# Reordering the last chunk's router and the sixth shared Silu at the end of a decoder layer's query phase

## The chip, the cores and the metric

One core of one Trainium2 chip runs the whole program. The metric is the device time of one execution in microseconds; lower is better. A time given for a kernel is the median of several executions.

## The reference

One decoder layer on x of shape (4, 1024, 256), float32, with a context of 77 rows for each of the 4 sequences. Three sublayers, each with a residual and a layer norm ahead of it:

```
x = x + linear_attention(layernorm(x))          # 16 heads of 16, 64 exponential features
x = x + cross_attention(layernorm(x), ctx)      # softmax over 77 context rows
x = x + mixture(layernorm(x))

def mixture(x):                                  # 4096 tokens
    shared = (silu(x @ sg.T) * (x @ su.T)) @ sd.T          # 704 wide
    shared = shared * sigmoid(x @ shared_gate.T)
    probs  = softmax(x @ gate_w.T)                         # 16 experts
    rw, sel = top_k(probs, 2);  rw = rw / rw.sum()
    return sum over the 2 chosen experts of rw * expert(x) + shared
```

## The kernel before, in words

The 4096 tokens are held as 32 tiles of 128 tokens, worked on in 8 chunks of 4 tiles (512 tokens). The kernel is written engine by engine, each engine's instructions in a fixed order, with semaphores between them: nothing schedules at run time, so where a call stands in an engine's list is when it is issued at the earliest.

There are four phases. The first makes keys, values and queries. The second, the query phase, takes chunk after chunk through both attentions and the third layer norm, in a software pipeline. The last is the mixture: the shared network, the routing (two choices of each token, counts for each expert, a slot for each token), the scatter of token rows into slots, the expert blocks, and the sum of their rows. The shared network runs over the same 8 chunks as units u = 0 to 7, each cut into 6 pieces f = 0 to 5 of the 704 inner rows (five of 128, the last of 64). A piece is: `gate_up(u, f)` on TensorE (PE), `silu(u, f)` on ScalarE (ACT), `hid(u, f)` on VectorE (DVE), which multiplies Silu and the other half, and `down(u, f)` on PE, which adds into the banks pO. Units 0 to 2 use plain float32 matmuls.

The change is at the seam of phases two and three. The last three chunks drain through the pipeline, and the pieces of unit 0 stand between their steps as filling. The steps of the last chunk (`last` = 7) that matter here, in the order of their data:

- `value_out(last)` (PE), `second_residual(last)` (DVE, lines L1480, L1365 and L1369), the reciprocal deviation on GpSimd (POOL, L461), `third_norm(last)` (DVE, L1375), which writes the normed tokens.
- `t3(last)` (PE, L1021) transposes them into the banks pT0 and pT1, `copy_x3(last)` (ACT, L643) copies both out, `router(last, pT[1])` (PE, 16 narrow matmuls of 32 columns) makes the logits, `copy_lt` (ACT, L656), `logits_t` (PE, L1098) turns them, and `logits` (DVE, L1533) stores them.
- then the routing of all 4096 tokens: `less_max` (DVE, L1648 and L1649), the exponential of the shared gate (ACT, L729) and of the logits (ACT, L730), and `gates_and_probabilities` (DVE, L1654 to L1658).

Silu and the exponential need different tables on ACT, and a switch is an ACT_TABLE_LOAD.

The waits that set the order here: `gate_up(u, f)` and `silu(u, f)` wait until `hid` of two pieces earlier is done; `hid(u, f)` waits until `down` of three pieces earlier is done, since it writes the buffer that this one read; `down(u, f)` waits for `hid(u, f)`; `router` waits for both copies of `copy_x3`; `shared_out(0)` (DVE, L1600), which adds unit 0 to the residual, waits for `down(0, 5)`. On DVE `shared_out(0)` stands ahead of `hid(1, 0)` and of the routing's next stages, which alternate with `hid(1, 0)` to `hid(1, 5)`. The routing's end, the slots, releases 64 scatters on POOL (L544); their end releases the expert blocks' first load on the SP queue (L420). All matmuls but transposes are recorded under the helper's line L816.

Of the kernel before, what the change touches and what calls it, by code (L numbers as in the profile page):

```python
# [9 lines left out]
ALU = mybir.AluOpType  # L10
ACT = mybir.ActivationFunctionType
AX_X = mybir.AxisListType.X
# [52 lines left out]
def wait(eng, sem, value):  # L65

    if not (isinstance(value, int) and value <= 0):
        eng.wait_ge(sem, value)


def decoder_layer(nc, x, ctxT, wqT, bq, wkT, bk, wvT, bv, woT, bo, orfT,
# [5 lines left out]
    with ExitStack() as ctx:  # L77
# [3 lines left out]
        def sem(name):  # L81
            return ctx.enter_context(nc.semaphore(name))

        def bank(name):
            return ctx.enter_context(nc.psum_tensor(name, [P, 512], F32))
# [150 lines left out]
        TMP = [ARENA[:, 4096 + 512 * i:4608 + 512 * i] for i in range(5)]  # L236
# [16 lines left out]
        pT = [bank("pT0"), bank("pT1")]  # L253
# [62 lines left out]
        rt_a = sem("rt_a")  # L316
# [18 lines left out]
        def apart(eng):  # L335

            eng.sem_inc(passed, 1)
# [222 lines left out]
        def _(act):  # L560
# [78 lines left out]
            def copy_x3(f):  # L639
                wait(act, x3t_save, 16 * f)  # L640
                for h in range(KD):
                    act.wait_ge(t3_ps, 2 * f + h + 1)
                    act.copy(X3T[:, h, :], pT[h][:, :]).then_inc(t3_a, 1)  # L643
# [9 lines left out]
            def copy_lt(f, bank):  # L653
                act.wait_ge(lt_ps, f + 1)
                wait(act, r_ps, f)
                act.copy(LGT, bank[:, 0:P]).then_inc(lt_ev, 1)  # L656
# [45 lines left out]
            def silu(u, f):  # L702
                i = NF * u + f
                act.wait_ge(g_ps, i + 1)
                wait(act, h_rdy, i - 1)

                act.activation(SIL[f % 2][P - SF[f]:P, :], pK[f % 2][0:SF[f], :], ACT.Silu).then_inc(silu_rdy, 1)  # L707

            last = CH - 1
# [11 lines left out]
            copy_p(last)  # L721
            silu(0, 2)
            silu(0, 3)
            copy_x3(last)
            silu(0, 4)
            copy_lt(last, pT[1])

            act.wait_ge(probe_max, 1)
            act.activation(SIG[:, :], LOG[:, :, E], ACT.Exp, scale=-1.0).then_inc(rt_a, 1)  # L729
            act.activation(TMP[1], TMP[0], ACT.Exp).then_inc(rt_a, 1)  # L730
            silu(0, 5)

            act.wait_ge(o_ps, 2 * CH)
            for f in range(NF):
# [79 lines left out]
        def _(pe):  # L814
            def mm(out_, lhsT, rhs, start=True, stop=True, **kw):
                return pe.matmul(out_, lhsT, rhs, start=start, stop=stop, **kw)  # L816
# [7 lines left out]
            def project(dst, w, src, m):  # L824

                for k in range(KD):
                    last = mm(dst[:, 0:src[k].shape[-1]], w[:, k, m * P:m * P + P], src[k], start=(k == 0), stop=(k == KD - 1))
                return last
# [189 lines left out]
            def transpose_chunk(src, ps):  # L1018
                for h in range(KD):
                    for j in range(TPC):  # L1020
                        last = pe.transpose(pT[h][:, j * P:j * P + P], src[:, j, h * P:h * P + P], IDENT[:, :])  # L1021
                    last.then_inc(ps, 1)
# [60 lines left out]
            def t3(f):  # L1083
                pe.wait_ge(ln[2][4], TPC * (f + 1))
                pe.wait_ge(x1, min(2 * f + 6, 2 * CH))
                transpose_chunk(XN3C, t3_ps)

            def router(f, bank):
                pe.wait_ge(t3_a, 2 * f + 2)
                for k in range(KD):  # L1090
                    for j in range(TPC):
                        last = mm(bank[EP * j:EP * j + EP, 0:P], GW[:, k, :], X3T[:, k, j * P:j * P + P],
                                  start=(k == 0), stop=(k == KD - 1), skip_group_check=True, tile_position=(0, EP * j))
                last.then_inc(lt_ps, 1)

            def logits_t(f, bank):
                pe.wait_ge(lt_ev, f + 1)
                pe.transpose(bank[:, P:2 * P], LGT, IDENT[:, :]).then_inc(r_ps, 1)  # L1098
# [57 lines left out]
            def gate_up(u, f):  # L1156
                i = NF * u + f
                wait(pe, h_rdy, i - 1)
                src = [XT[:, k, bass.ds(u * CT, CT)] for k in range(KD)]
                if f == NF - 1:  # L1160
                    project(pK[f % 2], SGU, src, 0).then_inc(g_ps, 1)
                else:
                    project(pK[f % 2], SG, src, f).then_inc(g_ps, 1)
                    project(pF[f % 2], SU, src, f).then_inc(u_ps, 1)

            def down(u, f):
                i = NF * u + f
                pe.wait_ge(h_rdy, i + 1)
                if f == 0:
                    wait(pe, s_res, TPC * u)  # L1170
                for j in range(TPC):

                    last = mm(pO[j // 2][:, D * (j % 2):D * (j % 2) + D], HT[f % 3][0:SF[f], j * P:j * P + P], SD[0:SF[f], f, :],
                              start=(f == 0 and j % 2 == 0), stop=(f == NF - 1 and j % 2 == 1), skip_group_check=True)
                last.then_inc(d_ps, 1)
# [58 lines left out]
            last = CH - 1  # L1234
# [34 lines left out]
            value_out(last)  # L1269
            gate_up(0, 4)  # L1270
            pe.wait_ge(x2, 2 * CH)
            for f in range(3):
                down(0, f)
            t3(last)
            down(0, 3)
            gate_up(0, 5)
            router(last, pT[1])
            down(0, 4)
            logits_t(last, pT[1])
            pe.wait_ge(x3t_save, 16 * 2)  # L1280
            gate_up(1, 0)
            down(0, 5)
# [77 lines left out]
        def _(dve):  # L1360
# [10 lines left out]
            def normalize(c, n, dst):  # L1371
                mv, rs = lnbuf[n][1], lnbuf[n][3]
                dve.wait_ge(ln[n][3], c + 1)
                for j in range(TPC):
                    dve.tensor_scalar(dst(j), X[:, TPC * c + j, :], mv[:, j, 0:1], rs[:, j:j + 1],  # L1375
                                      ALU.subtract, ALU.mult).then_inc(ln[n][4], 1)
# [99 lines left out]
            def residual(c, banks, ps, done):  # L1476
                for i in range(2):
                    dve.wait_ge(ps, 2 * c + i + 1)
                    xc = X[:, TPC * c + 2 * i:TPC * c + 2 * i + 2, :]
                    dve.tensor_tensor(xc, banks[i][:, :].rearrange("p (j d) -> p j d", j=2), xc, ALU.add).then_inc(done, 1)  # L1480
# [33 lines left out]
            def third_norm(e):  # L1514

                dve.wait_ge(t3_ps, 2 * e)
                dve.wait_ge(xn3_save, 16 * e)
                normalize(e, 2, lambda j: XN3C[:, j, :])

            def second_residual(f):  # L1520
                residual(f, pO, o_ps, x2)
                dve.wait_ge(x2, 2 * f + 2)
                apart(dve)
                stats(f, 2)
# [59 lines left out]
            def hid(u, f):  # L1584
                i = NF * u + f
                up = pF[f % 2]
                if f < NF - 1:
                    dve.wait_ge(u_ps, (NF - 1) * u + f + 1)
                else:
                    up = pK[f % 2]  # L1590
                dve.wait_ge(silu_rdy, i + 1)
                wait(dve, d_ps, i - 2)
                dve.tensor_tensor(HT[f % 3][0:SF[f], :], SIL[f % 2][P - SF[f]:P, :], up[P - SF[f]:P, :], ALU.mult).then_inc(h_rdy, 1)  # L1593
# [37 lines left out]
            def step(ins):  # L1631

                steps[0] += 1
                ins.then_inc(rt, 1)
                dve.wait_ge(rt, steps[0])

            def te(i):
                return TMP[i].rearrange("p (t e) -> p t e", e=E)

            def over_e(a):  # L1640
                return a[:, :, None].to_broadcast((P, T, E))

            MX, SUM, RSUM, M1, M2, PK1, PK2 = (SMALL[:, i, :] for i in range(7))
# [6 lines left out]

            def gates_and_probabilities():

                dve.wait_ge(rt_a, 2)
                step(dve.tensor_scalar(SIG[:, :], SIG[:, :], 1.0, None, ALU.add))  # L1654
                step(dve.reciprocal(SIG[:, :], SIG[:, :]))
                step(dve.tensor_reduce(SUM, te(1), AX_X, ALU.add))
                step(dve.reciprocal(RSUM, SUM))
                step(dve.tensor_tensor(te(2), te(1), over_e(RSUM), ALU.mult))  # L1658

            def first_choice():  # L1660

# [72 lines left out]
            last = CH - 1  # L1734
# [14 lines left out]
            logits(last - 1, pF[1])  # L1749
            hid(0, 2)  # L1750
            second_residual(last)
            third_norm(last)
            hid(0, 3)
            hid(0, 4)
            dve.wait_ge(ld_late, 16 * NLATE)
            logits(last, pT[1])
            less_max()
            hid(0, 5)
            gates_and_probabilities()
            shared_out(0)  # L1760
            for f, stage in enumerate((first_choice, second_choice, weights, running_counts, first_slots, slots)):
# [132 lines left out]
```

## Time and profile before

| | |
|---|---|
| median of 3 runs | 691.88 us (690.84 to 692.21) |
| profiled execution, its time | 689.56 us |
| profiled execution, its span | 687.5 us |
| PE busy in the span | 650.5 us (95%) |
| DVE busy | 404.5 us (59%) |
| ACT busy | 283.8 us (41%) |
| POOL busy | 234.5 us (34%) |
| mean granted TensorE clock | 0.995 of full speed |

Times in the trace are microseconds from the start of the span. The seam that the change touches lies at 345 to 372 us. The timeline gives each instruction's own start and duration; neighbours on PE overlap there by some 0.15 us, because matmuls are pipelined. The chain of waits cuts these overlaps away, so its pieces can be added.

### The profile page before, as it was taken

The numbers are of one execution on the slowest core, as the hardware profiler recorded it, in microseconds if no ns is written. First come the engines' busy times: TensorE is split into PE (matmuls) and PEld (weight loads), VectorE is DVE, ScalarE is ACT, GpSimd is POOL, SyncE is SP. The second block draws the span as 40 slices with busy tenths as digits, with TensorE's granted clock in tenths as the row PEclk, the third lists the DMA queues.
The fourth block names the chain that finished last, engine by engine and source line by source line (L and its number), as shares of the span: only waits on it lengthen the run. The fifth ranks groups of instructions, "written<-read, shape, count | busy, mean of one in ns | idle before, by whom it ended". The sixth has DMA issues, their size and how long they took to land.

```text
span 687.5 us, 15539 instructions
## 1 busy us (share of the span) xinstructions
PE 650.5 (95%) x6046; PEld 480.4 (70%) x6047; DVE 404.5 (59%) x898; ACT 283.8 (41%) x540; POOL 234.5 (34%) x245
## 2 busy tenths in 40 slices
PE   2999999989999999999998999999999999999986
PEld 2888888855566666657665556888867676766866
DVE  4655456335687867766536883543555565553677
ACT  2344444456555565532324221332334444444311
POOL 4222224000104452231000047777206565566050
PEclk9999999999999999999999999999999999999998
DMA  7941111100301100111110019522315454542863
GB/s 255 357 170 46 43 43 43 43 4 1 128 1 63 62 28 34 62 62 62 62 39 24 0 43 372 200 101 100 109 33 165 144 162 146 162 146 83 344 246 154
DMA packets 41600, 74.64 MB, mean 109 GB/s; under 512 B 6416, under 2 KB 29904, under 8 KB 40528
## 3 DMA queue, kind: packets, MB, share of 16 engines
q1 hardware_dynamic: 34048, 55.76, 23.2%
q0 software_dynamic: 6528, 17.90, 7.2%
q8 instruction: 32, 0.52, 0.3%
q10 hardware_dynamic: 976, 0.33, 0.2%
q14 instruction: 16, 0.13, 0.1%
HBM read 33.91 MB, written 31.67 MB: 95 GB/s over the span
## 4 chain that ended last, share of the span: by engine, by line
PE 80%; DVE 11%; issue 3%; DMA 2%; ACT 2%; POOL 1%; ACTq 0%; DVEq 0%; POOLq 0%; SPq 0%
PE pO L816 26%; PE pK L816 19%; PE pF L816 16%; PE pT L816 11%; PE pT L1298 2%; PE pT L1021 2%; DVE X L1837 2%; DMA BQK<-in_bq 1%; PE pT L836 1%; PE pF L1319 1%; DVE ln_st L1365 1%; DVE ARENA L1375 1%; DMA XN<-rows_y 1%; DVE WQO L1622 1%; DVE ARENA L1468 1%
## 5 line engine op out<-in xcount | busy, mean ns | idle before, releaser
L544 POOL DMA_INDIRECT slots_x<-XN,SLOT x64 | 66.2, 1034 | 68.4 <-DVE SLOT L1722 49.2
L459 POOL TENSOR_SCALAR ln_ve<-ln_mv 128x4 f32<-128x4 f32 x24 | 5.7, 238 | 231.0 <-DVE ln_mv L1369 230.2
L816 PE MATMUL pO<-SPLIT 128*128 128x256 f32 (+2 forms) x456 | 74.6, 311 | 2.7 <-DVE SPLIT L1393 1.4
L816 PE MATMUL pT<-SPLIT 128*128 128x256 f32 (+1 forms) x480 | 74.9, 308 | 0.0
L816 PEld LDWEIGHTS pT<-SPLIT 128*128 128x128 f32 x480 | 65.4, 191 | 10.5 <-issue 5.3
L816 PEld LDWEIGHTS pO<-SPLIT 128*128 128x128 f32 (+1 forms) x456 | 64.6, 191 | 10.3 <-DVE SPLIT L1626 2.1
L816 PE MATMUL pK<-ARENA,XN 128*64 x288 | 65.9, 382 | 2.1 <-DVE XN L1785 1.3
L551 POOL DMA_INDIRECT rows_y<-KVN,DEST x36 | 37.3, 1035 | 52.0 <-ACT KVN L795 43.0
L707 ACT ACTIVATE WQO<-pK 128x512 f32<-128x512 f32 (+1 forms) x48 | 28.3, 595 | 63.7 <-PE pK L816 62.8
L816 PEld LDWEIGHTS pK<-ARENA,XN 128*64 128x64 f32 x288 | 38.0, 137 | 23.2 <-issue 6.3
L816 PE MATMUL pK<-SPLIT 128*128 128x512 f32 x180 | 47.3, 398 | 3.2 <-DVE WQO L1622 2.2
L751 ACT CAST SPLIT<-WQO 128x512 fp32r<-128x512 f32 (+1 forms) x30 | 18.6, 621 | 64.2 <-DVE WQO L1622 64.2
L551 POOL DMA_INDIRECT rows_y<-XT,DEST x36 | 37.2, 1034 | 22.0 <-ACT XT L795 13.5
L816 PEld LDWEIGHTS pK<-SPLIT 128*128 128x128 f32 x180 | 32.2, 189 | 10.4 <-DVE WQO L1622 2.4
L1793 DVE TENSOR_TENSOR XN<-XN,pK 128x256 f32<-128x256 f32 x36 | 15.2, 421 | 41.3 <-ACT XN L787 41.3
L816 PE MATMUL pF<-SPLIT 128*128 128x512 f32 x150 | 38.2, 390 | 0.0
L1365 DVE BATCH_NORM_STATS2 ln_st<-X 128x6 f32<-128x256 f32 (+1 forms) x96 | 33.7, 413 | 6.6 <-DMA X<-in_x 4.5
L787 ACT ACTIVATE XN<-pK 128x256 f32<-128x256 f32 x36 | 13.8, 384 | 55.1 <-PE pK L816 55.1
L816 PE MATMUL pO<-SD,KVN 128*128 128x256 f32 (+1 forms) x144 | 34.2, 382 | 2.0 <-DVE KVN L1593 2.0
L816 PEld LDWEIGHTS pO<-SD,KVN 128*128 128x128 f32 (+1 forms) x144 | 26.8, 189 | 12.7 <-issue 6.1
L816 PE MATMUL pO<-XN 128*32 128x65 f32 (+1 forms) x1096 | 35.2, 232 | 0.0
L816 PE MATMUL pO<-ARENA,XN 128*64 x144 | 34.1, 379 | 0.9 <-DVE XN L1789 0.9
(238 smaller groups left out, 1506.9 us busy)
## 6 DMA issues: line engine op xcount, KB each, us to landing
slots_x<-ARENA SPq DMA_DIRECT2D x13, 720.0 KB, 6.7
XN<-slots_x SPq DMA_DIRECT2D x18, 520.0 KB, 3.7
X<-in_x SPq DMA_DIRECT2D x8, 512.0 KB, 6.5
XN<-ARENA SPq DMA_DIRECT2D x8, 512.0 KB, 3.3
XT<-ARENA SPq DMA_DIRECT2D x8, 512.0 KB, 3.1
ARENA<-in_wgu SPq DMA_DIRECT2D x2, 2048.0 KB, 14.3
XN<-rows_y SPq DMA_DIRECT2D x4, 1024.0 KB, 8.0
ARENA<-rows_y SPq DMA_DIRECT2D x4, 1024.0 KB, 16.5
```

Of the source, the lines that this page charges most:

```text
L544: pool.indirect_dma_start(pairs_x, bass.IndirectOffsetOnAxis(ap=SLOT[:, j, t:t + 1], axis=0), XN3T[:, t, 2 * j:2 * j + D + 2], None).then_ ...
L551: pool.indirect_dma_start(rows_y, bass.IndirectOffsetOnAxis(ap=DEST[:, n % 4, i:i + 1], axis=0), YE[n % 2][i], None).then_inc(ye_out[n % 2 ...
L707: act.activation(SIL[f % 2][P - SF[f]:P, :], pK[f % 2][0:SF[f], :], ACT.Silu).then_inc(silu_rdy, 1)
L751: act.copy(r32(HTH[f % 3][0:SF[f], :]), SIL[f % 2][0:SF[f], :]).then_inc(h_hi, 1)
L787: act.activation(ESIL[:, 2 * q:2 * q + 2, :], pK[q].rearrange("p (b d) -> p b d", b=2)[:, :, 0:FF], ACT.Silu).then_inc(e_silu, 1)
L816: return pe.matmul(out_, lhsT, rhs, start=start, stop=stop, **kw)
L836: last = pe.transpose(pT[h][:, j * P:j * P + P], XN[:, j, h * P:h * P + P], IDENT[:, :])
L1021: last = pe.transpose(pT[h][:, j * P:j * P + P], src[:, j, h * P:h * P + P], IDENT[:, :])
L1298: last = pe.transpose(pT[i // 2][:, D * (i % 2) + h * P:D * (i % 2) + h * P + P], XE[:, w, i, 2 + h * P:2 + h * P + P], IDENT[:, :])
L1365: dve.bn_stats(st[:, j, :], X[:, TPC * c + j, :]).then_inc(ln[n][0], 1)
L1793: dve.tensor_tensor(HEM[:, 2 * q:2 * q + 2, :], ESIL[:, 2 * q:2 * q + 2, :], pK[q].rearrange("p (b d) -> p b d", b=2)[:, :, FF:2 * FF], AL ...
L1837: dve.tensor_tensor(xc, xc, YG[c][:, :, w, :], ALU.add).then_inc(comb1 if w == 0 and c < CH - CP else comb, 1)
```

## The change

The calls are put in another order on three engines; none is added or removed. On PE `t3(last)` and `router(last)` come earlier among the `down` pieces, and `down(0, 3)` and `down(0, 4)` later. On ACT `silu(0, 4)` comes ahead of `copy_x3(last)`, and `silu(0, 5)` ahead of the routing's two exponentials, which also swap places. On DVE `hid(0, 3)` comes ahead of `third_norm(last)`, and the softmax steps of `gates_and_probabilities` ahead of its sigmoid steps, with a wait for the first exponential alone.

```diff
@@ scalar
             silu(0, 2)
             silu(0, 3)
+            silu(0, 4)
             copy_x3(last)
-            silu(0, 4)
             copy_lt(last, pT[1])
+            silu(0, 5)
 
             act.wait_ge(probe_max, 1)
+            act.activation(TMP[1], TMP[0], ACT.Exp).then_inc(rt_a, 1)
             act.activation(SIG[:, :], LOG[:, :, E], ACT.Exp, scale=-1.0).then_inc(rt_a, 1)
-            act.activation(TMP[1], TMP[0], ACT.Exp).then_inc(rt_a, 1)
-            silu(0, 5)
@@ tensor
             value_out(last)
             gate_up(0, 4)
             pe.wait_ge(x2, 2 * CH)
-            for f in range(3):
-                down(0, f)
+            down(0, 0)
+            down(0, 1)
             t3(last)
+            down(0, 2)
+            router(last, pT[1])
+            gate_up(0, 5)
+            logits_t(last, pT[1])
             down(0, 3)
-            gate_up(0, 5)
-            router(last, pT[1])
             down(0, 4)
-            logits_t(last, pT[1])
             pe.wait_ge(x3t_save, 16 * 2)
             gate_up(1, 0)
             down(0, 5)
@@ vector, gates_and_probabilities
+                dve.wait_ge(rt_a, 1)
+                step(dve.tensor_reduce(SUM, te(1), AX_X, ALU.add))
+                step(dve.reciprocal(RSUM, SUM))
+                step(dve.tensor_tensor(te(2), te(1), over_e(RSUM), ALU.mult))
                 dve.wait_ge(rt_a, 2)
                 step(dve.tensor_scalar(SIG[:, :], SIG[:, :], 1.0, None, ALU.add))
                 step(dve.reciprocal(SIG[:, :], SIG[:, :]))
-                step(dve.tensor_reduce(SUM, te(1), AX_X, ALU.add))
-                step(dve.reciprocal(RSUM, SUM))
-                step(dve.tensor_tensor(te(2), te(1), over_e(RSUM), ALU.mult))
@@ vector
             second_residual(last)
+            hid(0, 3)
             third_norm(last)
-            hid(0, 3)
             hid(0, 4)
```

On PE, between `gate_up(0, 4)` and `gate_up(1, 0)`; `pO<-SD,KVN` is `down` (x4 for one piece), `pT<-IDENT,ARENA 128x128 x8` is `t3`, `pK<-XT,SGU` is `gate_up(0, 5)`, `pT<-ARENA,GW` is `router`, and L1098 is `logits_t`:

```order
-L816 MATMUL pO<-SD,KVN 128x256 x12
-L1021 MATMUL pT<-IDENT,ARENA 128x128 x8
-L816 MATMUL pO<-SD,KVN 128x256 x4
+L816 MATMUL pO<-SD,KVN 128x256 x8
+L1021 MATMUL pT<-IDENT,ARENA 128x128 x8
+L816 MATMUL pO<-SD,KVN 128x256 x4
+L816 MATMUL pT<-ARENA,GW 32x128 x8
 L816 MATMUL pK<-XT,SGU 128x512 x2
-L816 MATMUL pT<-ARENA,GW 32x128 x8
-L816 MATMUL pO<-SD,KVN 128x256 x4
 L1098 MATMUL pT<-IDENT,ARENA 128x128
+L816 MATMUL pO<-SD,KVN 128x256 x8
```

The transposes move ahead of the third `down`, the router ahead of `gate_up(0, 5)`, and two `down` pieces behind `logits_t`.

On ACT, in the same place, with the semaphores that each row waits for; L707 is `silu`, L643 `copy_x3`, L656 `copy_lt`:

```order
+L707 ACTIVATE WQO<-pK 128x512 [waits h_rdy,g_ps] x2
+L643 COPY ARENA<-pT 128x512 [waits t3_ps,x3t_save]
+L643 COPY ARENA<-pT 128x512 [waits t3_ps]
+L656 COPY ARENA<-pT 128x128 [waits r_ps,lt_ps]
+L707 ACTIVATE WQO<-pK 64x512 [waits h_rdy,g_ps]
+L730 ACT_TABLE_LOAD
+L730 ACTIVATE ARENA<-ARENA 128x512 [waits probe_max]
+L731 ACTIVATE SIG<-LOG 128x32
+L707 ACT_TABLE_LOAD [waits h_rdy,g_ps]
+L707 ACTIVATE WQO<-pK 128x512 [waits o_ps]
```

The Silu of 64 rows, `silu(0, 5)`, now stands ahead of the load of the exponential's table and of both exponentials. The load back to Silu's table now stands at `silu(1, 0)`, and waits with it for `gate_up(1, 0)`.

On DVE, where `third_norm(last)` is L1375 before and L1376 now, and `hid` is L1593 before and L1594 now. Before:

```order
L1369 BN_AGGR ln_mv<-ln_st 128x2 x3
L1375 TENSOR_SCALAR ARENA<-X,ln_mv,ln_rstd 128x256 [waits ln2_rstd,xn3_save,t3_ps]
L1375 TENSOR_SCALAR ARENA<-X,ln_mv,ln_rstd 128x256 x3
L1593 TENSOR_TENSOR KVN<-WQO,pF 128x512 [waits d_ps,silu_rdy,u_ps] x2
L1533 COPY LOG<-pT 128x68 [waits r_ps,ld_late]
```

and with the change:

```order
L1370 BN_AGGR ln_mv<-ln_st 128x2 x3
L1594 TENSOR_TENSOR KVN<-WQO,pF 128x512 [waits d_ps,silu_rdy,u_ps]
L1376 TENSOR_SCALAR ARENA<-X,ln_mv,ln_rstd 128x256 [waits ln2_rstd,xn3_save,t3_ps]
L1376 TENSOR_SCALAR ARENA<-X,ln_mv,ln_rstd 128x256 x3
L1594 TENSOR_TENSOR KVN<-WQO,pF 128x512 [waits d_ps,silu_rdy,u_ps]
L1534 COPY LOG<-pT 128x68 [waits r_ps,ld_late]
```

`hid(0, 3)`, with its wait for a `down` (d_ps), now stands ahead of the last chunk's norm.

## Rows read from the trace of the kernel before

**Rows 1.** The page's chain that ended last, its shares by engine.

```profile
PE 80%; DVE 11%; issue 3%; DMA 2%; ACT 2%; POOL 1%; ACTq 0%; DVEq 0%; POOLq 0%; SPq 0%
```

**Rows 2.** Waits of 345 to 425 us: waiter, releaser, us in all, times, longest.

```profile
PE pO L816 <- DVE KVN L1593: 2.0, 2, 1.8
```

**Rows 3.** Timeline of PE: start us, us, instruction, [idle before, releaser].

```profile
369.80 1.99 PE L816 MATMUL pO<-SD,KVN 64*128 64x256 f32 x8 [1.84 <-DVE KVN L1593]
```

**Rows 4.** Chain of waits, 340 to 425 us: start us, us, what.

```profile
352.42 5.18 PE pO L816 x24
357.60 0.87 PE pT L1021 x8
358.47 1.73 PE pO L816 x8
360.20 1.72 PE pK L816 x4
361.92 0.57 PE pT L816 x16
362.49 1.92 PE pO L816 x8
364.42 0.12 PE pT L1098
...
364.89 0.70 DVE SMALL L1648
365.61 0.70 DVE ARENA L1649
...
367.13 1.28 ACT L707
...
368.43 0.60 ACT WQO L707
...
369.05 0.70 DVE KVN L1593
...
369.80 1.99 PE pO L816 x8
```

**Rows 5.** Chain of waits, 400 to 413 us: the last piece of unit 1.

```profile
401.22 1.94 PE pO L816 x8
```

**Rows 6.** Timeline of DVE at the norm and at `shared_out(0)`, then ACT's `copy_x3`.

```profile
353.47 1.38 DVE L1375 TENSOR_SCALAR ARENA<-X,ln_mv,ln_rstd 128x256 f32<-128x256 f32 x4 [1.69 <-POOL ln_rstd L461]
354.77 0.68 DVE L1593 TENSOR_TENSOR KVN<-WQO,pF 128x512 f32<-128x512 f32 x1
...
372.21 1.66 DVE L1600 SCALAR_TENSOR_TENSOR X<-pO,SIG,X 128x256 f32<-128x256 f32 x4
...
358.13 1.07 ACT L643 COPY ARENA<-pT 128x512 f32<-128x512 f32 x2 [11.46 <-PE pT L1021]
```

**Rows 7.** Timeline of PE at the two chunks before: `t3` behind a wait.

```profile
317.74 1.52 PE L1021 MATMUL pT<-IDENT,ARENA 128*128 128x128 f32 x8 [1.31 <-DVE ARENA L1375]
319.06 3.19 PE L816 MATMUL pO<-XWO,ARENA 128*128 128x256 f32 x8
...
337.79 1.09 PE L1021 MATMUL pT<-IDENT,ARENA 128*128 128x128 f32 x8 [1.07 <-DVE ARENA L1375]
338.71 1.89 PE L816 MATMUL pO<-XWO,ARENA 128*128 128x256 f32 x8
```

**Rows 8.** Timeline of PE's weight loads at the later of the two.

```profile
337.78 0.85 PEld L1021 LDWEIGHTS pT<-IDENT,ARENA 128*128 128x128 f32 x8 [1.22 <-DVE ARENA L1375]
```

**Rows 9.** Windows: us, busy (instructions) of PE, PEld, DVE, ACT, POOL, clock, DMA.

```profile
319.00:320.00 1.00, 1.00 (x5) 0.82 (x4) 0.82 (x6) 0.67 (x2) 0.23 (x1) 0.50 0.89 302
...
368.00:370.00 2.00, 0.20 (x1) 0.21 (x2) 0.88 (x3) 1.96 (x5) 0.00 (x0) 1.00 0.00 0
```

**Rows 10.** Timeline of the SP queue, then of PE: the experts' first load and transposes.

```profile
489.54 0.94 SPq L420 DMA_DIRECT2D XN<-slots_x  x2
...
502.10 1.09 PE L1298 MATMUL pT<-IDENT,XN 128*128 128x128 f32 x8
```

## The prediction

> **What bounds the kernel now.** I read the page's chain first: PE holds 80% of it [rows 1], so only time that PE loses on the chain is worth having. Then the waits of the seam and of what follows, 345 to 425 us: PE waits for another engine only twice, 2.0 us in all, and 1.8 of it is one wait, for a `hid` [rows 2]. The timeline says which: `down(0, 5)`, the one with 64 rows, starts at 369.80 after 1.84 us idle [rows 3]. The chain of waits shows the cause [rows 4]: `logits_t` ends at 364.54, DVE takes the maximum off the logits (until 366.31), ACT makes two exponentials, loads Silu's table (1.28), runs `silu(0, 5)` (0.60), DVE runs `hid(0, 5)` (0.70), and PE goes on. Yet the Silu's own input, `gate_up(0, 5)`, was ready at 360.20 + 1.72 = 361.92. A Silu that needs nothing of the routing stands behind it on ACT.
>
> **The change, part by part.** Starts below are worked out in the chain's pieces, which add up without overlap.
>
> *ACT, `silu(0, 5)` ahead of the exponentials.* It will run as soon as `gate_up(0, 5)` is through, and `down(0, 5)` waits for nothing. Without its wait it would start when `gate_up(1, 0)` ends, a piece of twice four matmuls at 1.72: 364.42 + 0.12 + 3.44 = 367.98. It ended at 369.80 + 1.99 = 371.79 [rows 4]. The same piece of unit 1, not held up, took 1.94 [rows 5], and 367.98 + 1.94 = 369.92. Term: **-1.87 us**.
>
> *DVE, `hid(0, 3)` ahead of the norm.* This adds a wait, and queued behind it on DVE is `third_norm(last)`, for which `t3` on PE waits. `hid(0, 3)` needs `down(0, 0)`, which ends at 352.42 + 5.18/3 = 354.15 [rows 4]. The norm began at 353.47 before, since POOL's deviation was ready then [rows 6]. Now `hid` begins at 354.19, if the step from PE to DVE takes the 0.04 or so that the one from DVE to PE takes (369.75 to 369.80 [rows 4]). The norm begins 0.60 later (0.68, less the 0.08 by which the next instruction began before the norm's 1.38 was over [rows 6]). It is ready at 354.79 + 1.38 = 356.17, on PE at 356.22.
>
> *PE, `t3` sooner.* It now follows two `down` pieces: 352.42 + 2/3 x 5.18 = 355.87. It waits 356.22 - 355.87 = 0.35. Then it pays for starting behind a wait: 1.09 at full clock [rows 7], against 0.87 without [rows 4], 0.22 more. Term: **+0.57 us**. Its bounds: nothing, if the norm were as early as before (354.85 [rows 6]); and 0.35 + 1.52 - 0.87 = 1.00 by the other `t3` behind a wait, which ran at a lower clock [rows 7]. I take the 1.09, since the clock was full at the seam.
>
> The load of the transposes' weights had waited together with them, 1.22 idle for the same norm [rows 8], so none of it was done ahead. The Trainium skill, "TensorE: Matmul & The Clock Gate", Part 2 (the step on LDWEIGHTS), says that PE pulls weight loads ahead of matmuls in flight; by it the 0.22 would go and the sum would be -1.52. The trace does not agree where the load is itself what waits.
>
> *PE, the router and what follows.* `t3` ends at 356.22 + 1.09 = 357.31, `down(0, 2)` at 359.04. `copy_x3` ended at 359.20 before, 1.60 after `t3` began [rows 4, 6]; now about 357.9, a whole 1.1 before the router. The piece behind the router costs 1.92 in place of 1.73 [rows 4]. That was `down(0, 4)` and is now `gate_up(0, 5)`; the 0.19 is paid once either way, term 0 (at best -0.19). The router ends at 359.61, `gate_up(0, 5)` at 361.53, `logits_t` at 361.65, two `down` at 365.11, `gate_up(1, 0)` at 368.55, `down(0, 5)` at 370.49. `copy_lt` has the 1.92 of `gate_up(0, 5)` as cover and is shorter than one `copy_x3` half. `hid(0, 4)` is free from 356.2 and needed at 363.4.
>
> *Routing on DVE and ACT.* The logits come 364.54 - 361.65 = 2.9 sooner. `less_max` took until 1.77 behind them, so now 363.4. `silu(0, 5)` ends at 362.15 and the exponentials' table is in at 363.43, so they start at once; both took 0.8 (366.31 to 367.13), and `hid(0, 5)` fits beside them. The gates' five steps took 369.75 to 372.21, 2.46 [rows 4, 6]; they end at about 366.7. Then `shared_out(0)` waits for `down(0, 5)`, until 370.5, against 372.21 before. DVE moves by 1.7, more than PE's 1.3, so it cannot hold PE up in unit 1. The swap of the exponentials and of the gate steps is thus worth nothing: it lies under 3.8 us of DVE idle. Should that cover go, it could bring at most a part of the exponentials' 0.8. Silu's table load now waits for `gate_up(1, 0)` (first half done at 366.83), so `silu(1, 0)` ends near 368.7, before `shared_out(0)` frees DVE for `hid(1, 0)`.
>
> *SP and POOL.* The store of the normed rows goes out 1.3 later, that of the transposed ones 1.3 sooner; `gate_up(1, 1)`, which waits for the latter, comes over 10 us behind it. The 64 scatters start about 1.7 sooner. Their end released the experts' load at 489.54, and PE used it at 502.10 [rows 10], 12.6 later: worth nothing.
>
> *Downstream.* From 371.8 to 425 PE leads. The one other wait there, 0.2 [rows 2], hangs through DVE on PE's own `down(1, 5)` and moves along. Nothing later is tied to absolute time.
>
> **Sum:** -1.87 + 0.57 = **-1.30 us**. Against the profiled execution: 689.56 - 1.30 = 688.26. The median of the runs stands 2.32 above that execution, and I take the forecast from the median: 691.88 - 1.30 = **690.6**. A measurement of this kernel can tell about 0.2% from no change, 1.38 us, so the forecast sits 0.08 inside. Whether it reads faster or same is nearly a coin toss, though the mechanism is plain.
>
> **The rivals.**
>
> 1. *`t3` hardly waits, or starts without surcharge.* For it: 0.35 is a difference of modelled ends. Against: `hid(0, 3)` cannot run before `down(0, 0)`, by order and wait. A gain of 1.87 to 1.52, so 690.0 to 690.4. Chance 0.24. The skill's rule on weight loads, above, would put it at the upper of the two.
>
> 2. *The clock falls at the new quiet place, and the kernel is slower.* Two chunks earlier PE idled 1.31, and in the transposes behind it the granted clock went to 0.50, the 1.2 GHz level [rows 7, 9]. The price: `t3` 1.52 against 1.09, the next matmuls 3.19 against 1.89 [rows 7], 1.7 us. Now 0.35 idle, 1.09 of transposes and, one `down` later, the narrow router lie at 356 to 360. One such fall and the change ends at 691.88 - 1.30 + 1.7 = 692.3; it decides once a fall costs over 1.3. Against: 1.84 idle at 368 left the clock at 1.00 [rows 9], and behind 1.07 at 337 `t3` took only 1.09 [rows 7]. Chance 0.09.
>
> 3. *The clock falls at 368 in most executions of before.* The change takes away the seam's longest idle. If the profiled execution was lucky, another 1.7 is won: 688.9. The only support is that the three runs lie 1.3 to 2.7 above the profiled one, which may be anything. Chance 0.10.
>
> 4. *The gain is given back later,* in routing, scatters or experts: 691.9. The slacks above speak against it. Chance 0.09. That the change doesn't do what it says, with `silu(0, 5)` still behind a table load, would give 691.88 + 0.57 = 692.4; the new order has the Silu ahead of the load, so 0.01.
>
> **How the numbers follow.** The forecast has 0.47. A third of it falls beyond 0.2% by scatter (0.15), as do nearly all of rivals 1 and 3 (0.31): faster 0.46. Slower by over 0.2% needs 693.3, which takes half of rival 2 with scatter, and odd cases: 0.06. The rest, 0.48, is same. The range takes the terms' bounds (a gain of 0.87 to 2.06, so 689.8 to 691.0), some 0.6 of the median's own scatter on each side, and reaches on toward rivals 2 and 4: 689.2 to 692.0. It leaves out the upper half of rival 2 and most of rival 3.
>
> **What would show it.** `down(0, 5)` follows `gate_up(1, 0)` without idle. `t3(last)` starts near 356.2 after about 0.35 idle for the norm, and lasts 1.1. `hid(0, 3)` starts near 354.2, released by `down(0, 0)`. `shared_out(0)` starts near 370.5 after almost 4 us of DVE idle. The experts start 1.3 sooner. I am wrong in mechanism if PE idles elsewhere between 357 and 370, if a clock below 1.00 shows there, or if the lead at `down(0, 5)` is not kept to the end.

## The result and the profile after

The change is faster by more than was forecast: 688.42 us median of 5 runs (685.69 to 689.0) against 691.88 of 5 (690.55 to 692.46), ratio 0.9948, interval 0.9929 to 0.9968. Run once more beside a part of the experiments, it gave 0.9961 (0.9944 to 0.9978). I had said 690.6, and 689.2 to 692.0 as the range. The profiled execution took 688.62 (span 686.5), only 0.94 under the profiled one of before. So the two profiles differ by somewhat less than I forecast, and the medians by 3.46, nearly three times the forecast. That gap is the subject of this document.

The chain of waits of the changed kernel at the seam (start us, us, what), beside [rows 4]:

```profile
352.00 1.74 PE pO L816 x8
...
353.87 0.09 DVE KVN L1594
...
354.48 1.39 DVE ARENA L1376 x4
...
355.91 1.09 PE pT L1021 x8
357.01 1.73 PE pO L816 x8
358.74 0.57 PE pT L816 x16
359.31 1.91 PE pK L816 x4
361.22 0.11 PE pT L1098
361.33 3.46 PE pO L816 x16
364.79 1.72 PE pK L816 x4
366.50 1.72 PE pF L816 x4
368.22 1.92 PE pO L816 x8
```

From `logits_t` on, PE alone is on the chain: two `down` pieces, `gate_up(1, 0)`, `down(0, 5)`. The four pieces of DVE and ACT in [rows 4] are gone. In their place the chain goes once through DVE, ahead of `t3`.

The timeline of DVE (start, duration, instruction, [idle before, releaser]), beside [rows 6]:

```profile
353.87 0.69 DVE L1594 TENSOR_TENSOR KVN<-WQO,pF 128x512 f32<-128x512 f32 x1 [2.50 <-PE pO L816]
354.48 1.38 DVE L1376 TENSOR_SCALAR ARENA<-X,ln_mv,ln_rstd 128x256 f32<-128x256 f32 x4
...
370.25 1.66 DVE L1601 SCALAR_TENSOR_TENSOR X<-pO,SIG,X 128x256 f32<-128x256 f32 x4 [3.98 <-PE pO L816]
```

`hid(0, 3)` waits for `down(0, 0)` and holds the norm up, as worked out; before `shared_out(0)` DVE idles 3.98. The timeline of PE at the two places, beside [rows 3]:

```profile
355.91 1.09 PE L1021 MATMUL pT<-IDENT,ARENA 128*128 128x128 f32 x8 [0.46 <-DVE ARENA L1376]
...
368.15 1.99 PE L816 MATMUL pO<-SD,KVN 64*128 64x256 f32 x8
```

`t3` idles 0.46 and lasts 1.09; `down(0, 5)` no longer waits. On ACT:

```profile
361.26 0.59 ACT L707 ACTIVATE WQO<-pK 64x512 f32<-64x512 f32 x1 [1.62 <-PE pK L816]
361.87 1.28 ACT L730 ACT_TABLE_LOAD   x1
363.16 0.63 ACT L730 ACTIVATE ARENA<-ARENA 128x512 f32<-128x512 f32 x1
...
366.57 1.28 ACT L707 ACT_TABLE_LOAD   x1 [2.64 <-issue]
```

`silu(0, 5)` runs with the `gate_up` that feeds it, and the load back to Silu's table waits until 366.57, beside PE's work.

To compare executions I use one stretch, from the start of `down(0, 0)` to the start of the first matmul of the experts' counts (routing work that stands among the pieces of unit 1), both from the timeline of PE. Before the stretch, executions differ by up to 2 us (`down(0, 0)` started between 351.09 and 353.10 in the 14 profiles of this study, the two of before and after among them). Behind it, from the counts to the experts' first transposes, all 14 agree at 116.5 us.

| profile of | `down(0, 0)` | counts | stretch | clock at 0.50 behind the wait for |
|---|---|---|---|---|
| before, the one read for the prediction | 352.25 | 385.57 | 33.32 | none |
| before, e1 | 351.90 | 388.56 | 36.66 | 6.8 us |
| before, p1 | 351.09 | 387.75 | 36.66 | 6.8 us |
| before, p2 | 351.47 | 386.43 | 34.96 | 3.4 us |
| the change | 351.84 | 383.93 | 32.09 | none |
| the change, e7 | 353.10 | 385.18 | 32.08 | none |

At full clock the change is worth 33.32 - 32.09 = 1.23 us. The rest fits what before loses in three profiles of four.

### The profile page after: what moved, and what is told of

Same layout as the page of the kernel before. It is cut to its first block, busy times and chain, and to the rows that moved or that the text cites. A ratio compares the mean times of both kernels' runs of the same rounds, so it can differ in the third digit from the quotient of the medians.

```text
span 686.5 us, 15540 instructions
## 1 busy us (share of the span) xinstructions
PE 651.0 (95%) x6046; PEld 480.7 (70%) x6047; DVE 404.0 (59%) x898; ACT 284.0 (41%) x540; POOL 233.7 (34%) x245
## 4 chain that ended last, share of the span: by engine, by line
PE 81%; DVE 11%; issue 3%; DMA 2%; ACT 1%; POOL 1%; ACTq 0%; DVEq 0%; POOLq 0%; SPq 0%
PE pO L816 25%; PE pK L816 20%; PE pF L816 16%; PE pT L816 11%; PE pT L1299 2%; PE pT L1021 2%; DMA BQK<-in_bq 1%; PE pT L836 1%; DVE ln_st L1366 1%; DVE ARENA L1376 1%; PE pF L1320 1%; DMA XN<-rows_y 1%; DVE SPLIT L1627 1%; DVE ARENA L1469 1%; DVE X L1601 1%
## 5 line engine op out<-in xcount | busy, mean ns | idle before, releaser
L707 ACT ACTIVATE WQO<-pK 128x512 f32<-128x512 f32 (+1 forms) x48 | 28.5, 595 | 69.9 <-PE pK L816 69.0
```

## The experiments

The rival to my own account is that the clock falls behind the wait that the change removes (rival 3 of the prediction). "Path" below is the account of the prediction (only the order of the waits counts); "clock" is the rival. A "fall" is a stretch in which the granted clock is at 0.50.

### e1, p1, p2: before again

No edit. What was expected:

> The kernel before once more, under its own name, so that the span and mean granted clock of each of its executions are seen. Path theory (only PE's waits at full clock count, the change is worth 1.3 us and the rest of the measured 3.5 is something else): ratio 1.000, mean clocks of 0.996 to 0.998 as the changed kernel's executions had. Clock theory (the 1.84 us wait makes the clock fall in most executions of before): ratio 1.000 too, but most mean clocks at or under 0.995, since one fall of 3.4 us to half speed takes 0.0025 off the mean; spans go down as the clock goes up.

> Before again, for its profile alone: clock theory expects in about two of three profiles of before a granted clock of 0.50 for several us from about 370 on, and unit 1's first down piece about 3.3 us late; path theory expects none.

> As p1: a further profile of before, two of three with the clock at 0.50 behind the wait by the clock theory.

e1: ratio 0.9999 (0.9989 to 1.0009), p1 and p2 one execution each, 691.37 and 691.24. The timeline of PE in e1:

```profile
365.73 1.88 PE L816 MATMUL pF<-XT,SU 128*128 128x512 f32 x4
369.44 2.88 PE L816 MATMUL pO<-SD,KVN 64*128 64x256 f32 x8 [1.83 <-DVE KVN L1593]
372.26 3.78 PE L816 MATMUL pK<-XT,SG 128*128 128x512 f32 x4
375.83 2.57 PE L816 MATMUL pF<-XT,SU 128*128 128x512 f32 x4
378.24 1.89 PE L816 MATMUL pO<-SD,KVN 128*128 128x256 f32 x8
```

and the windows (us; busy of PE, PEld, DVE, ACT, POOL; granted clock, DMA share, GB/s):

```profile
368.00:370.00 2.00, 0.56 (x3) 0.50 (x4) 1.22 (x3) 1.96 (x6) 0.00 (x0) 1.00 0.00 0
370.00:372.00 2.00, 2.00 (x7) 1.34 (x5) 1.73 (x3) 0.19 (x1) 0.00 (x0) 0.60 0.00 0
372.00:374.00 2.00, 2.00 (x3) 0.83 (x3) 1.57 (x4) 0.00 (x0) 0.00 (x0) 0.50 0.00 0
374.00:376.00 2.00, 2.00 (x4) 0.83 (x3) 1.97 (x4) 0.00 (x0) 0.00 (x0) 0.50 0.03 8
376.00:378.00 2.00, 2.00 (x5) 0.88 (x4) 1.90 (x4) 1.50 (x4) 0.00 (x0) 0.70 0.00 0
```

The same wait as in [rows 3], 1.83, and then the clock is at 0.50, the 1.2 GHz level, from about 1 us after `down(0, 5)` has begun. The four matmuls of `gate_up(1, 1)` take 3.78 where they took 1.88 at full clock. PE reads as fully busy throughout: the loss does not look like a wait. The windows of p1, then of p2, show it twice more:

```profile
367.00:370.00 3.00, 1.37 (x6) 1.17 (x7) 1.98 (x5) 2.34 (x6) 0.00 (x0) 0.94 0.00 0
370.00:373.00 3.00, 3.00 (x6) 1.46 (x5) 2.43 (x6) 0.00 (x0) 0.00 (x0) 0.50 0.00 0
373.00:376.00 3.00, 3.00 (x5) 1.22 (x4) 2.90 (x6) 0.82 (x3) 0.00 (x0) 0.50 0.02 5
```

```profile
370.00:373.00 3.00, 3.00 (x7) 1.46 (x6) 2.81 (x7) 0.00 (x0) 0.00 (x0) 0.58 0.00 0
373.00:376.00 3.00, 3.00 (x7) 1.29 (x6) 2.90 (x6) 1.40 (x4) 0.00 (x0) 0.85 0.02 5
```

By the table a fall costs 36.66 - 33.32 = 3.34 us, or 34.96 - 33.32 = 1.64; the mean over the four profiles is (0 + 3.34 + 3.34 + 1.64) / 4 = 2.1. The mean granted clock of an execution agrees: 0.9938 over 63 executions of before shown beside these runs, 0.9968 over the 17 of the change and of e7. The difference, 0.003 of 688 us, is 2.1 us of lost clock.

The profiled execution of before was not simply spared. Its clock fell at 318 instead, ahead of the seam [rows 7, 9]. The same transposes in e1:

```profile
318.45 1.09 PE L1021 MATMUL pT<-IDENT,ARENA 128*128 128x128 f32 x8 [1.31 <-DVE ARENA L1375]
```

From the `t3` ahead of these to `down(0, 0)`, before took 43.20 us, and e1, p1 and p2 took 42.15 to 42.17: the fall at 318 cost 1.05. In the six profiles of this study that keep 0.98 us or more of the wait at `down(0, 5)`, exactly one of the two falls came each time: at 318 in before and e10, at the wait in e1, p1, p2 and e9. Whether one keeps the other away is not shown. So the small difference between the two profiles first compared says little: the one of before holds a fall at 318, and the one of the change holds one near the end (granted clock 0.57 over 664 to 668).

### e4 and e5: unread matmuls in the wait

Before, with matmuls into a PSUM bank that is idle there; their result is never used. The edit of e4 is below; e5 has `range(2)` in place of `range(4)`:

```diff
             gate_up(1, 0)
+            for i in range(4):
+                mm(pT[0][:, :], SG[:, 0, 0:P], XT[:, 0, bass.ds(0, CT)])
             down(0, 5)
```

> Before, with four matmuls of 512 columns into an idle PSUM bank (their result is never read) put on PE where it waits for hid(0, 5), about 1.72 us beside the 1.84 of idle. Path theory: no change, ratio 1.000 (0.9998 to 1.0005). Clock theory: no path gained but no idle left at 368, so fewer falls of the clock, mean clocks near 0.997 and about 2 us less: ratio 0.997.

> Before, with two unread matmuls of 512 columns in PE's wait for hid(0, 5) in place of e4's four. A matmul of that size took 0.86 us, not the 0.43 I had reckoned, so e4's four filled 3.44 us and put 1.6 us on the path; two fill 1.72 of the 1.84 and put nothing on it. Path theory: ratio 1.000. Clock theory, by e4 (0.6 us under before in spite of the 1.6): 2.2 us under before, ratio 0.9968, no clock below 1.00 at 370, mean clocks mostly 0.996 and over.

e4: 690.41, ratio 0.9989 (0.998 to 0.9997), with a stretch of 34.85, so 1.53 us of path added and yet no slower kernel: 0.6 under before, with an interval that ends just short of no change. I had mis-sized it: one such matmul takes 0.86, not 0.43. e5, with the right number: 688.71 against 691.14, ratio **0.9972** (0.9959 to 0.9985). Its timeline of PE and its windows:

```profile
365.50 1.88 PE L816 MATMUL pF<-XT,SU 128*128 128x512 f32 x4
367.21 1.88 PE L816 MATMUL pT<-XT,SG 128*128 128x512 f32 x4
369.21 1.99 PE L816 MATMUL pO<-SD,KVN 64*128 64x256 f32 x8
371.13 1.98 PE L816 MATMUL pK<-XT,SG 128*128 128x512 f32 x4
```

```profile
367.00:370.00 3.00, 2.88 (x9) 1.27 (x8) 1.43 (x4) 2.92 (x6) 0.00 (x0) 1.00 0.00 0
370.00:373.00 3.00, 3.00 (x11) 1.62 (x10) 2.90 (x7) 0.00 (x0) 0.00 (x0) 1.00 0.02 5
```

`down(0, 5)` starts 17.54 us after `down(0, 0)`, as in [rows 3, 4] (369.80 against the table's 352.25: 17.55), the stretch is 33.32, so no path was won. The kernel does strictly more work and is 2.4 us faster. The path theory, ratio 1.000, falls; the clock theory's 2.2 is met. The 12 executions each of e4 and of e5 had a mean clock of 0.9968, the same as the change, where before had 0.9938.

### e10 and e9: less and more of the wait

The same place in before; e10 has one unread matmul, e9 none, but `pe.wait_ge(rt, 6)` ahead of `down(0, 5)`, the end of the gates.

> Before, with one unread matmul of 512 columns (0.86 us) in the wait of 1.84, which leaves about 1.0 us idle. Path theory: ratio 1.000. Clock theory: between before and e5: the falls at 370 grow rarer or go; ratio 0.997 to 0.9985. If the 1.0 left still does what 1.84 did, ratio 1.000 with mean clocks as in before.

> Before, with PE's wait ahead of down(0, 5) made longer: it also waits until DVE has finished the gates, some 4.2 us of idle in place of 1.84. Path theory: PE starts 2.4 us later, ratio 1.0035. Clock theory: as the 2.4, and the clock falls behind the wait in every execution and not in two of three, so up to another 1.1 us: ratio 1.0035 to 1.005, mean clocks of 0.993 and less.

e10: 689.82, ratio 0.998 (0.9965 to 0.9995), between before and e5, though its interval overlaps that of e5. The wait left is 0.98, from its timeline of PE, and the clock stood at 1.00 behind it in this profile:

```profile
369.98 1.99 PE L816 MATMUL pO<-SD,KVN 64*128 64x256 f32 x8 [0.98 <-DVE KVN L1594]
```

Its 12 executions had a mean clock of 0.9954, between the two as well; its one profile had a fall at 318, so it cannot say whether a wait of 0.98 is short enough. e9: 695.81, ratio 1.0063 (1.004 to 1.0086). Its timeline of PE at the wait, then its windows:

```profile
371.30 3.78 PE L816 MATMUL pO<-SD,KVN 64*128 64x256 f32 x8 [4.27 <-DVE ARENA L1659]
```

```profile
370.00:373.00 3.00, 1.70 (x4) 1.42 (x5) 1.18 (x3) 0.00 (x0) 0.00 (x0) 0.50 0.00 0
373.00:376.00 3.00, 3.00 (x6) 1.57 (x6) 0.82 (x3) 0.00 (x0) 0.00 (x0) 0.50 0.00 0
376.00:379.00 3.00, 3.00 (x5) 1.35 (x4) 2.93 (x7) 0.18 (x1) 0.00 (x0) 0.50 0.02 5
379.00:382.00 3.00, 3.00 (x9) 1.60 (x8) 2.86 (x5) 1.32 (x4) 0.00 (x0) 0.83 0.00 0
```

The wait is 4.27 there, the clock is down before it ends (0.50 from 370 on, and PE starts at 371.30), and it stays down for 10.2 us. The stretch is 40.00, 6.68 over before at full clock, of which 4.27 - 1.84 = 2.43 is wait and the rest, 4.25, is put down to the clock. I had expected at most 1.0050; the longer wait had a longer fall behind it, which I had not allowed for. That the fall comes in every execution rests on one profile and on the mean clock of the six, 0.9907.

### e2 and e6: either half of the change alone

e2 is before with `silu(0, 5)` alone moved ahead of the exponentials; e6 is the change with it moved back behind them.

The edit of e2, against before:

```diff
+            silu(0, 5)
             act.wait_ge(probe_max, 1)
             act.activation(SIG[:, :], LOG[:, :, E], ACT.Exp, scale=-1.0).then_inc(rt_a, 1)
             act.activation(TMP[1], TMP[0], ACT.Exp).then_inc(rt_a, 1)
-            silu(0, 5)
```

> Before, with silu(0, 5) alone moved ahead of both exponentials; PE and DVE in their old order. Path theory: the term of 1.87 alone, no wait at the last t3, down(0, 5) without idle: about 690.0, ratio 0.9973. Clock theory: the same plus the falls of the clock that the wait caused, about 687.8, ratio 0.994.

> The change, with silu(0, 5) back behind both exponentials and Silu's table load on ACT. Since the logits come 2.9 us sooner, silu(0, 5) should end near 366.1 and hid(0, 5) near 366.8 on the clock of my prediction, ahead of 368.55, when down(0, 5) can start: no wait there. Path theory for the change's gain (each of the two parts removes the wait by itself): equal to the change, ratio to before 0.9948 as measured, of which 1.30 us path and the rest clock. If the Silu's move is what matters, it is slower than the change by up to 1.9 us.

e2: 687.42 against 691.05, ratio 0.9951 (0.9935 to 0.9966), stretch 31.41: 1.91 us of path, where I had the term as 1.87. e6: 687.79, ratio 0.9952 (0.9932 to 0.9971), stretch 32.08, the change's own. Its timeline of ACT:

```profile
364.13 1.28 ACT L707 ACT_TABLE_LOAD   x1
365.43 0.59 ACT L707 ACTIVATE WQO<-pK 64x512 f32<-64x512 f32 x1
```

The Silu still stands behind the routing and a table load, but the logits come so much sooner that it is over at 366.02, ahead of `down(0, 5)` at 368.35. Each half removes the wait by itself; the Silu's move does it without the added wait at `t3`.

### e3 and e8: the norm ahead of `hid(0, 3)` again, and the two earlier waits filled

```diff
+            third_norm(last)
             hid(0, 3)
-            third_norm(last)
```

e3 is the change with that edit. e8 is e3 with this besides, in `t3(f)`, ahead of its wait for the norm:

```diff
+                if f in (CH - 3, CH - 2):
+                    pe.wait_ge(x1, 2 * CH)
+                    mm(pT[0][:, :], SG[:, 0, 0:P], XT[:, 0, bass.ds(0, CT)])
```

> The change, with hid(0, 3) back behind third_norm(last) on DVE. The t3 of the last chunk should find the norm ready and last 0.87 with no idle ahead of it, and down(0, 5) should start 0.57 sooner than in the change. Path theory: 690.0, ratio 0.9973. Clock theory: 0.57 under the change's 688.4, 687.9, ratio 0.9942. If the swap on DVE brings something that I overlooked, it is slower than the change.

> e3 (the change with the norm ahead of hid(0, 3)), with one unread matmul of 512 columns (0.86 us) in each of the two waits of PE ahead of t3 of chunks 5 and 6 (1.31 and 1.07 us idle in before). Path theory: equal to e3, ratio 0.994. Clock theory: the falls at 318 that the profiled execution of before and that of e4 showed (about 1.0 us each time) go as well, so up to 0.5 us under e3 in the median, and a narrower spread: ratio 0.9933.

e3: 687.1, ratio 0.994 (0.9926 to 0.9954). Its timeline of PE:

```profile
352.06 3.62 PE L816 MATMUL pO<-SD,KVN 128*128 128x256 f32 x16
355.51 1.04 PE L1021 MATMUL pT<-IDENT,ARENA 128*128 128x128 f32 x8
```

`t3` has no idle ahead of it, and the stretch is 31.41, 0.68 under the change. So putting `hid(0, 3)` ahead of the norm on DVE costs 0.68 and brings nothing here. Nor do the earlier router on PE and the swap of the exponentials add anything to the Silu's move: e2, which has neither, has the same 31.41. The medians (687.1 against 688.42 and 688.63) point the same way, but the intervals of the ratios overlap; the stretch is what shows it. e8: 687.04, ratio 0.9941 (0.9924 to 0.9959): no better than e3 that could be told, though no clock below 1.00 shows ahead of 680 in either profile. A fall at 318 came in 3 of the 14 profiles (before, e4, e10), at 1.05 each; e3's own profile had none, so how often it comes and whether filling removes it stay open. e3 has the lowest median of the versions whose work is all needed (687.1; e2 has 687.42, not told apart), and e2 has the same stretch by moving one line.

### e7: the change again

> The change once more, beside the others on the same chip. Both theories: ratio 0.9948 as first measured (0.9935 to 0.996); it is the yardstick for e6 and e8.

688.63 against 691.14, ratio 0.9961 (0.9944 to 0.9978), stretch 32.08. The expected band of 0.9935 to 0.996 is just missed by the ratio; 1.23 of path and 2.1 of clock, 3.3 us, would be 0.9952, which the intervals of both measurements of the change include. In this set the medians differ by 2.5 and the mean clocks (0.9940 and 0.9968) by 1.9 us, so the clock's share is known to about 1 us only.

## Why the prediction was wrong

*What bounds the kernel*: right as to waits. The wait of 1.84 was the seam's one wait of PE, and its cause was as read. What the clock loses behind it was missing.

*The ACT term, -1.87*: right, 1.91 in the stretch of e2.

*The DVE and PE term, +0.57*: nearly right, 0.68 by e3 against the change. `t3` lasted the 1.09 that I took. It waited 0.46, not 0.35: `hid(0, 3)` began 2.03 after `down(0, 0)` on the timeline, where I had 1.94, so the step from PE to DVE was longer than the one from DVE to PE that I borrowed. The Trainium skill, "TensorE: Matmul & The Clock Gate", Part 2, says that weight loads are pulled ahead of matmuls in flight. I had concluded from it that the 0.22 of starting behind a wait would go, which it does not say of loads that wait themselves. The row has 1.09 again, and the loads of these transposes waited for the norm too, 0.85 idle, so nothing was loaded ahead. From start to start the transposes took 0.93 behind the wait and 0.87 in e3; the other 0.16 of the 0.22 is the overlap with the `down` ahead of them, which the wait takes away.

*Router, copies, routing, SP, POOL, downstream*: right. No other idle on PE; `gate_up(0, 5)` behind the router took 1.91, where I had 1.92; DVE idled 3.98 ahead of `shared_out(0)`, where I had 3.8; the counts-to-experts time was the same 116.5 in every profile, so nothing was given back.

*The sum, -1.30*: 1.23 at full clock (1.91 - 0.68), right as a path. Its two misses, 0.04 and 0.11, are small and partly offset each other.

*The step that failed* is the next one: "The median of the runs stands 2.32 above that execution, and I take the forecast from the median". I took a difference made at full clock in one execution as the difference of the medians, though the change removes an idle behind which the clock can fall. The sum thus put the clock behind the wait at nothing; the runs show 0, 1.64, 3.34 and 3.34 us of it, 2.1 on average, which comes on top of the 1.23. The row that I used against a fall (1.00 at 368 [rows 9]) came from the one profile of four in which it did not fall. The mechanism was rival 3, at a chance of 0.10, and there too the size was off: I gave a fall 1.7 us, from the durations in [rows 7], where it was 1.64 or 3.34 at the wait. Even the fall in those rows cost only 1.05 in the end: e1 has an idle of 0.60 at 324.91 there, for DVE, which the slower PE did not have. A hint was in the times: three runs that all lay 1.3 to 2.7 above the profiled one, of which I wrote that this "may be anything". Worked out afterwards, with the mean of 2.1, the forecast would have been 691.88 - 1.30 - 2.1 = 688.5; 688.42 was measured. So close an agreement is partly luck, with four profiles behind the 2.1.

*Rival 2*, a fall at the new wait: it did not come in either profile of the change, nor in e6, with 0.45 idle there. *Rival 1* did not come either (the wait was 0.46), nor *rival 4* (116.5 in every profile).

## What to carry to other kernels

Price a wait of the matmul engine at its own length and at what the clock does behind it: here 1.84 us of idle cost about 2 us more on average, as much as itself, in time that the profiles book as busy matmuls. Look at whether the profiled execution stands with the other runs before a sum made on it is carried over; if it lies apart from all of them, ask what it lacks or has that they do not, and take a second profile of the kernel before. When a wait can be removed on either of two engines, try the edit that adds no wait of its own first: one moved Silu shortened the stretch here by as much as the reordering of three engines, and by 0.68 us more.

## What the runs showed of the hardware

Two matmuls whose result nobody reads, 1.72 us of work in a wait of 1.84, made the kernel 2.4 us faster (688.71 against 691.14) with the path unchanged to 0.01 us.

Behind the same wait, with the same code, the clock was at 0.50 for 0, 3.4 or 6.8 us in four profiles, and for 10.2 at a wait of 4.27. The profile with 0 had a fall of 3.4 us some 50 us earlier, at 318, and the other three had none there. What decides between them inside one program is not shown by these runs. Nor is it shown which share of the executions has a fall; the mean clocks, 0.9938 against 0.9968, give only its average.
